# A graph network's message stage: GpSimd's gathers no longer wait for TensorE's turned sides

## The edit

The second wait of GpSimd's loop goes; the wait for a free slot stays.

```diff
@@ -1313,7 +1313,6 @@
             def pool_program(pool):
                 for q in range(Q):
                     hold(pool, h_mm, q - GS + 1)
-                    hold(pool, turned, q)
                     pool.nop(nofuse=True)
                     for j in range(J):
                         pool.indirect_dma_start(gathered[:, q % GS, j, :], None, msg_table,
```

## The program it belongs to

```python
x = _layernorm(x + _L0_gnn_ref(...), axis=-1)
x = _layernorm(x + _L1_gnn_ref(...), axis=-1)      # this stage
x = _layernorm(x + _L2_gnn_ref(...), axis=-1)
x = _layernorm(x + _L3_gnn_ref(...), axis=-1)

def _L1_gnn_ref(node_states, edge_index, edge_rel_emb, W1, b1, W2, b2, Wn, bn, gamma, beta):
    src, dst = (edge_index[0], edge_index[1])
    m_input = jnp.concatenate([node_states[src], node_states[dst], edge_rel_emb], axis=-1)
    h = jax.nn.relu(m_input @ W1 + b1)
    messages = jax.nn.relu(h @ W2 + b2)
    agg = jax.ops.segment_sum(messages, dst, num_segments=node_states.shape[0])
    updated = node_states + jax.nn.relu(agg @ Wn + bn)
    return _layer_norm(updated, gamma, beta)
```

## Baseline

| | |
|---|---|
| time, median of 3 runs (lowest, highest) | 3115.39 us (3112.03, 3117.71) |
| the profiled execution: time, span | 3128.23 us, 3126.3 us |
| mean granted clock of TensorE | 0.677 |
| busy over the span: TensorE, VectorE, ScalarE, GpSimd | 2072.5, 1597.0, 1177.8, 1687.8 us |
| the stage's gathers (L1319), first to last start | 953.0 to 1634.9 us |
| L1319: busy, mean of one, idle before them | 397.5 us, 956 ns, 429.1 us |

### Profiler output for the unedited kernel

How to read it: one execution, slowest core, us unless ns; L and a number is a source line. 1 busy time by engine, 2 the same in 40 slices (tenths; PEclk the granted TensorE clock), 3 DMA queues, 4 the chain that set the end, 5 groups by cost and what they waited for, 6 DMA issues and landing times. The chain is left out here.

```text
span 3126.3 us, 39454 instructions
## 1 busy us (share of the span) xinstructions
PE 2072.5 (66%) x9935; PEld 1670.4 (53%) x9935; DVE 1597.0 (51%) x4408; ACT 1177.8 (38%) x3329; POOL 1687.8 (54%) x1704
## 2 busy tenths in 40 slices
PE   5336796877775778788783356767777654545367
PEld 2235675766654667676662255655655433333257
DVE  4246777786751233423232245656687664544256
ACT  2245555565422223232331234444544322222144
POOL 3366656565204655565652666666646666666600
PEclk9655555556557889899986555556567676666679
DMA  6654434443103223232322444444432222222264
GB/s 224 229 141 129 121 111 133 117 126 111 48 9 87 69 67 82 65 81 65 81 69 60 125 121 118 119 121 122 123 98 73 76 76 73 70 71 72 65 232 148
DMA packets 244613, 322.43 MB, mean 103 GB/s; under 512 B 105346, under 2 KB 160931, under 8 KB 243045
## 3 DMA queue, kind: packets, MB, share of 16 engines
q0 software_dynamic: 66560, 163.90, 18.6%
q1 hardware_dynamic: 177797, 155.67, 16.7%
HBM read 257.60 MB, written 63.38 MB: 103 GB/s over the span
## 5 line engine op out<-in xcount | busy, mean ns | idle before, releaser
L1319 POOL DMA_INDIRECT e_gathered<-msg_src_table,src_idx x416 | 397.5, 956 | 429.1 <-issue 272.6
L696 POOL DMA_INDIRECT e_gathered<-rel_src_table,rel_idx x416 | 430.4, 1035 | 315.3 <-issue 260.0
L1868 POOL DMA_INDIRECT e_kv<-kv_table,src_idx x416 | 410.5, 987 | 278.0 <-issue 199.5
L1882 POOL DMA_INDIRECT rows_by_src<-e_kv,e_row x416 | 423.7, 1018 | 229.0 <-issue 198.6
L1956 PE MATMUL e_ps_q<-e_window,e_spread 64*128 64x128 f32 x1664 | 336.9, 367 | 153.2 <-issue 67.8
L1956 PEld LDWEIGHTS e_ps_q<-e_window,e_spread 64*128 64x128 f32 x1664 | 293.7, 264 | 222.8 <-issue 208.3
L2093 ACT ACTIVATE e_spread<-e_offsets,e_minus_lane 64x512 f32<-64x512 f32 x208 | 149.4, 718 | 550.5 <-remote 334.1
L754 PE MATMUL e_ps_r<-e_window,e_spread 64*128 64x128 f32 x832 | 204.7, 420 | 167.4 <-DMA e_window<-rel_dst_table 125.1
L1992 PE MATMUL e_ps_a<-e_onehot,e_weighted 128*128 128x128 f32 (+1 forms) x832 | 185.8, 395 | 143.0 <-DVE e_weighted L2241 67.2
L754 PEld LDWEIGHTS e_ps_r<-e_window,e_spread 64*128 64x128 f32 x832 | 176.2, 310 | 193.9 <-DMA e_window<-rel_dst_table 135.9
L1992 PEld LDWEIGHTS e_ps_a<-e_onehot,e_weighted 128*128 128x128 f32 x832 | 166.7, 297 | 168.9 <-DVE e_weighted L2241 110.8
(11 more groups left out here) (446 smaller groups left out, 4287.2 us busy)
## 6 DMA issues: line engine op xcount, KB each, us to landing
n_rows<-rows_by_src SPq DMA_DIRECT2D x26, 1032.0 KB
e_offsets<-group_offsets SPq DMA_DIRECT2D x208, 128.0 KB
e_keys<-tile_keys SPq DMA_DIRECT2D x104, 128.0 KB
e_window<-rel_dst_table SPq DMA_DIRECT2D x416, 32.0 KB
e_mixed<-in_edge_attr_dram SPq DMA_DIRECT2D x103, 128.0 KB
rel_src_table<-t_up SPq DMA_DIRECT2D x5, 2560.0 KB
e_gathered<-rel_src_table,rel_idx POOLq DMA_INDIRECT x416
e_gathered<-msg_src_table,src_idx POOLq DMA_INDIRECT x416
```

The costliest lines, as they stand in the source:

```text
L696: pool.indirect_dma_start(gathered[:, q % GS, j, :], None, rel_table, bass.IndirectOffsetOnAxis(ap=rel_idx[:, q * J + j:q * J + j + 1], ax ...
L1319: pool.indirect_dma_start(gathered[:, q % GS, j, :], None, msg_table, bass.IndirectOffsetOnAxis(ap=src_idx[:, q * J + j:q * J + j + 1], ax ...
L1868: pool.indirect_dma_start(kv[:, q % RING, j, :], None, kv_table, bass.IndirectOffsetOnAxis(ap=src_idx[:, q * J + j:q * J + j + 1], axis=0) ...
L1882: pool.indirect_dma_start(in_order, bass.IndirectOffsetOnAxis(ap=row[:, q // 2 % RS, q % 2 * J + j:q % 2 * J + j + 1], axis=0), kv[:, slot ...
```

## Timing with the edit

Change in run time: +0.39%.

The kernel takes 3130.57 us (median of 34 runs, 3118.52 to 3142.76) against 3118.05 us before (34 runs, 3105.88 to 3133.6): a ratio of 1.0039, 95% interval 1.0028 to 1.0050, about 12 us slower. The forecast was 3103 us, faster.

A forecast was written before the change was run, and what follows sets the result against it. It took late gathers, paced by TensorE's turns, to cost 25.3 us of waits, with part of each pair set by late release instead. Half was counted: 3115.4 - 12.6, about 3103 us, range 3060 to 3128.

The forecast's parts named there:

- gathers would no longer be late: Message stage: GpSimd needs about 5 us a group against 6.56, so with a lead up to 25 us of waits go.
- 12.6 us of gain: Message stage: half of TensorE's 25.3 us of weight-load waits for gathered rows comes off the time, nothing for TensorE's own work.
- the way to the other side: Stage start: engines held while GpSimd issues six groups in one 30 us run; 14 us added, 3129 us; slower 0.22.
- opening the loop between GpSimd and TensorE: Message stage: if GpSimd and TensorE only pace each other, the loop opens and the gain reaches 50 us.
- one pause in every tenth pair: Message stage, slower case: losing one 2.61 us pause's worth of progress in every tenth pair or so adds 14 us.

## Afterwards

### Why the prediction was wrong

**The main cause.** The kernel is 12 us slower because GpSimd, free to fill six slots, issues 28 gathers in one run of 34.6 us at the start of the stage, and the other engines hardly get on meanwhile. ScalarE took up sides that TensorE had turned 16 us earlier only 0.24 us after the run had ended, TensorE stood idle for 16.95 us waiting for that copy, and the first bias addition came 15.0 us later than before. The run costs wherever it lies: with GpSimd held to three groups ahead, and still no wait for the turned sides, the time was that of before (0.9998, 0.9978 to 1.0018), while with the wait put back for the first six groups alone the run and the hold came later, the hold at group 3, and the kernel was 0.70% slower.

**That gathers would no longer be late: right.** The weight loads' 25.3 us of waits for gathered rows are gone without rest, and the loads' idle time in all fell from 83.1 to 61.8 us.

**The step that failed: the sum had 12.6 us of gain and nothing for the start.** I took half of the waits for rows off the time and counted the first unbroken run of gathers, which I had named as the way to the other side, as nothing. It cost 15.0 us at group 0, and 15.8 us in a second trace. Of the gain none shows in the first trace: from group 5 to group 80 the distance to the kernel before is 14.0 us at the start and 14.9 us at the end, 6.47 us a group where it was 6.46. The waits for rows were replaced: the messages now wait 12.0 us for VectorE's bias addition where they waited 1.7 us, and the waits ahead of TensorE's matmuls between 995 and 1600 us came to 123.0 us against 118.9 us. In the second trace 7.8 us were won over the same groups (16.2 us behind at group 5, 8.4 at group 80), so a small gain is not excluded: at group 80 the two traces of the change differ by 6.5 us. In mid-stage late gathers did not set the pace. VectorE went on only when GpSimd's run was over, before the change and after it; that this was the limit itself fits the traces, but no run shows it by itself.

**That opening the loop between GpSimd and TensorE might give 50 us: wrong.** TensorE's turns are hardly shorter while GpSimd issues, however far ahead it is: 6.46 us a group before, 6.47 and 6.36 us in two traces of the change.

**The way to the other side (first six groups in one run of 30 us, 3129 us): right in direction and mechanism; in size by luck.** That the others are held while GpSimd issues without a pause is what happened. But I had spread 14 us thinly over the stage, one pause in every tenth pair; it was lost at once, 15.0 us at group 0, stayed, and 7.3 us of it came back between group 80 and the last, most of that after GpSimd's last gather, which stood 16.3 us earlier than before. The two profiled executions differ by 7.6 us at the stage's last group and by 4.9 us in span; the rest up to the 12 us between the medians is not placed by a trace, since single executions of one kernel lie up to 28 us apart. Measured once more beside before on another chip, the change cost 0.22% (0.03% to 0.41%), 7 us.

**My first reading of the cause, that only an unbroken run costs, was too narrow.** With GpSimd pausing for its own rows after every second group no run was longer than eight, the start was as early as before, and yet group 20 was 10.4 us behind and the kernel 0.42% slower (0.23% to 0.60%). The long hold was gone; where the time went instead is not placed, since short holds of 2 us and more are about as many in the kernel of before (41) as here (46). What all slow kernels share is that GpSimd's gathers are issued sooner than TensorE needs them: 33 to 35 us ahead of the last group's bias addition in those that were free at the end, 9.2 us before the change. The kernel with only the first six groups free, which gave its lead back, lost 0.30%. As an estimate from these numbers: a lead larger by 33.1 - 9.2 = 23.9 us of issuing cost 16.7 us by group 20, and 9.1 us of that were back at the last group. That it is the lead which has to be paid is thus argued, not shown: the kernel held to three groups had both a smaller lead and a closer pacing by TensorE, and no run separates the two.

**What stays open.** Why the engines are held was not found. It is not VectorE alone: with the wait put back for the first six groups ScalarE stood for 22.55 us and VectorE for 25.25 us, both for what TensorE had finished. TensorE itself stood, in the long holds, for ScalarE's copy and started about 0.15 us after it. It is what comes from TensorE that is taken up late: inside that same run ScalarE answered VectorE within 0.1 us. Since the profile models the ends of matmuls, the traces do not tell a late signal from a late end. The Trainium skill, "SBUF — State Buffer", section "SBUF: two separate sides", describes a lock on ports that VectorE and GpSimd share, by which GpSimd's descriptors have to wait for VectorE. That does not fit: in the run the gathers kept their 0.94 us and 0.30 us between them, and ScalarE, which by that section never waits for anyone at the ports, was late. The Trainium skill, "Advanced Engine Details and Errata", section "Miscellaneous Facts", gives 50 to 100 ns for reading a semaphore; here the turned sides were taken up after 16 us, which a reading of that length does not explain. A run of other GpSimd work of the same length, which would tell the gathers from the engine, was not tried.

### What to carry to other kernels

A wait that looks superfluous, because the data it guards needs no guard, can still be what paces an engine that harms the others while it works; before it goes, look at what that engine will do in one stretch without it, above all while its buffers are empty. Give a gathering engine no more lead than the wait for its rows needs: three groups did here, and six cost 12 us (7 us when measured again). And a wait that vanishes from the table of waits is worth nothing if the steady pace (here 12.3 us for the pair of groups shown) stays: the engine then waits for the next thing.

### What the runs showed of the hardware that was not expected

- While GpSimd issued 24 or 28 indirect gathers in a row (0.94 us each, 0.30 us between), ScalarE stood for up to 22.55 us and VectorE for up to 25.25 us over work that TensorE had finished, and TensorE up to 18.94 us for ScalarE's copy. ScalarE went on only 0.2 to 4.1 us after the run's end, VectorE once 9.7 us after it, though ScalarE got a single step through in the midst of a run (977.26).
- SyncE was slowed as well: its direct transfers at the stage's start, about 0.5 us apart before the change, were 0.7 to 2.1 us apart during the long run (973.70, 975.11, 976.50 and 978.59 in its timeline).
- With GpSimd held to three groups ahead, a run of 12 gathers that ended at 958.19 held nobody: the first result of TensorE that was taken up late after the change was here done only at 960.9.
